# Four bias rows moved from fp32 to three-part bf16 matmuls in a two-layer graph network

## What was changed

Four bias rows (the feed-forward's output, keys and values, the mix output, the gates) enter as one bf16 matmul each, over three partitions. Their loads are broadcast to three partitions. The split into three parts becomes a function: it is called once more ahead of layer 0, and four times in the preparation of layer 1, on VectorE, with a wait of TensorE for it. The load of the feed-forward's output bias counts on the semaphore of the first weights.

```diff
-        b2r = sb("b2r", [1, D])
+        b2r = sb("b2r", [3, D])
-        blh = sb("blh", [3, 3, D], BF16)
+        blh = sb("blh", [3, 4, D], BF16)
+        mbh = sb("mbh", [3, 3 * D + 4], BF16)
...
+            def three_parts(to, b, width, n):
+
+                rest1, rest2, acc = [t[0:3, 0:width] for t in (ty, xs, xls)]
+                mid = x1s[0:3, 0:D // 2].bitcast(BF16)[:, 0:width]
+                dve.tensor_copy(to, b).then_inc(s_bias_parts, 1)
                 dve.wait_ge(s_bias_parts, n + 1)
+                dve.tensor_tensor(rest1, b, to, ALU.subtract).then_inc(s_bias_parts, 1)
+                dve.tensor_scalar(acc, to, ident[0:3, 0:1], None, ALU.mult).then_inc(s_bias_parts, 1)
                 dve.wait_ge(s_bias_parts, n + 3)
                 dve.tensor_copy(mid, rest1).then_inc(s_bias_parts, 1)
                 dve.wait_ge(s_bias_parts, n + 4)
                 dve.tensor_tensor(rest2, rest1, mid, ALU.subtract).then_inc(s_bias_parts, 1)
                 dve.scalar_tensor_tensor(out=acc, in0=mid, scalar=ident[0:3, 1:2], in1=acc, op0=ALU.mult, op1=ALU.add).then_inc(s_bias_parts, 1)
                 dve.wait_ge(s_bias_parts, n + 6)
+                dve.scalar_tensor_tensor(out=to, in0=rest2, scalar=ident[0:3, 2:3], in1=acc, op0=ALU.mult, op1=ALU.add).then_inc(s_bias_parts, 1)
+                dve.wait_ge(s_bias_parts, n + 7)
+            for k in range(4):
+                three_parts(blh[:, k, :], bl[:, k, :] if k < 3 else b2r[:, :], D, 7 * k)
...
             dve.wait_ge(s_prepT, 3)
             dve.tensor_copy(Wg[:, :, D:D + 8], B[4][:, 0:16].rearrange("p (c h) -> p c h", c=KC)).then_inc(s_prep, 1)
             dve.tensor_copy(bqc, B[5][:, 0:KC]).then_inc(s_prep, 1)
+            dve.wait_ge(s_prep, 8)
+            for k, (lo, b) in enumerate(((0, bkv[:, 0:D]), (D, bkv[:, D:2 * D]), (2 * D, b2m), (3 * D, gbr))):
+                three_parts(mbh[:, lo:lo + b.shape[1]], b, b.shape[1], 29 + 7 * k)
             dve.wait_ge(s_scaled, NB + TB)
...
-            pe.wait_ge(s_bias_parts, 22)
+            pe.wait_ge(s_bias_parts, 29)
...
-                    pe.matmul(B[4 + k][0:P, 0:D], ones[:, :], b2r[:, :], start=True, stop=False)
+                    pe.matmul(B[4 + k][0:P, 0:D], onesh[:, :], blh[:, 3, :], start=True, stop=False)
...
             pe.wait_ge(s_prep, 10)
+            pe.wait_ge(s_bias_parts, 57)
...
-                pe.matmul(kv_of(b), ones[:, :], bkv, start=False, stop=True).then_inc(s_proj, 1)
+                pe.matmul(kv_of(b), onesh[:, :], mbh[:, 0:2 * D], start=False, stop=True).then_inc(s_proj, 1)
...
-                    pe.matmul(B[4 + k][0:P, 0:D], ones[:, :], b2m, start=True, stop=False)
+                    pe.matmul(B[4 + k][0:P, 0:D], onesh[:, :], mbh[:, 2 * D:3 * D], start=True, stop=False)
...
-                pe.matmul(psO[0:P, 0:4], ones[:, :], gbr, start=False, stop=True).then_inc(s_gates, 1)
+                pe.matmul(psO[0:P, 0:4], onesh[:, :], mbh[:, 3 * D:3 * D + 4], start=False, stop=True).then_inc(s_gates, 1)
```

More of the change, by code:

```diff
@@ L182, in build @@
         gbias = bigv[0:P, 2320:2320 + D]
-        bkv = bigv[0:1, 2576:2576 + 2 * D]
+        bkv = bigv[0:3, 2576:2576 + 2 * D]
         bq = bigv[0:1, 3088:3088 + D]
-        b2m = bigv[0:1, 3344:3344 + D]
+        b2m = bigv[0:3, 3344:3344 + D]
         b3 = bigv[0:P, 3600:3600 + 5 * D]
@@ L194, in build @@
         dg4 = bigv[0:4, 5420:5424]
-        bmean = bigv[0:1, 5424:5440]
-        gbr = bigv[0:1, 5440:5444]
+        bmean = bigv[0:3, 5424:5440]
+        gbr = bigv[0:3, 5440:5444]
         gl, gx, gr2, ga, gp = [bigv[0:P, 5444 + k * 4 * NB:5444 + (k + 1) * 4 * NB].rearrange("p (b h) -> p b h", b=NB) for k in range(5)]
@@ L442, in _ @@
                 sp.dma_start(bl[:, k, :], I[f"L0_gnn_b{k+1}l"].rearrange("(a d) -> a d", a=1).broadcast_to((3, D))).then_inc(s_sage_w, 16)
+            sp.dma_start(b2r[:, :], I["L0_ffn_b2"].rearrange("(a d) -> a d", a=1).broadcast_to((3, D))).then_inc(s_sage_w, 16)
             sp.dma_start(Wqkv[:, :, :], I["L0_mix_Wqkv"].rearrange("(c p) d -> p c d", p=128)).then_inc(s_mix_w, 16)
@@ L448, in _ @@
             sp.dma_start(b1c[:, :], I["L0_ffn_b1"].rearrange("(c p) -> p c", p=128), allow_slow_non_contiguous=True).then_inc(s_ffn_w, 16)
-            sp.dma_start(b2r[:, :], I["L0_ffn_b2"].rearrange("(a d) -> a d", a=1)).then_inc(s_ffn_w, 16)
             sp.wait_ge(s_runs, 3)
@@ L498, in _ @@
                 to = bq if t == 0 else bkv[:, (t - 1) * D:t * D]
-                sp.dma_start(to.rearrange("p (h e) -> p h e", h=8), bs[t]).then_inc(s_biases, 16)
+                sp.dma_start(to.rearrange("p (h e) -> p h e", h=8), bs[t] if t == 0 else bs[t].broadcast_to((3, 8, 32))).then_inc(s_biases, 16)
             sp.dma_start(gbias, row(I["L1_gnn_bias"]).broadcast_to((P, D))).then_inc(s_biases, 16)
-            sp.dma_start(b2m, row(I["L1_mix_b2"])).then_inc(s_biases, 16)
+            sp.dma_start(b2m, row(I["L1_mix_b2"]).broadcast_to((3, D))).then_inc(s_biases, 16)
             sp.dma_start(b3[:, 0:D], row(I["L1_ffn_sb3"]).broadcast_to((P, D))).then_inc(s_biases, 16)
             sp.dma_start(b3[:, D:5 * D], I["L1_ffn_eb3"].rearrange("(a e) d -> a (e d)", a=1).broadcast_to((P, 4 * D))).then_inc(s_biases, 16)
-            sp.dma_start(gbr, row(I["L1_ffn_gb"])).then_inc(s_biases, 16)
+            sp.dma_start(gbr, row(I["L1_ffn_gb"]).broadcast_to((3, 4))).then_inc(s_biases, 16)
             sp.wait_ge(s_outer, NB // TB + 1)
@@ L785, in _ @@
                 dve.tensor_copy(W, B[6 + k % 2][:, :].rearrange("p (c o) -> p c o", c=KC)).then_inc(s_wT_out, 1)
[L787 to L792, removed]
+            def three_parts(to, b, width, n):
+                rest1, rest2, acc = [t[0:3, 0:width] for t in (ty, xs, xls)]
+                mid = x1s[0:3, 0:D // 2].bitcast(BF16)[:, 0:width]
+                dve.tensor_copy(to, b).then_inc(s_bias_parts, 1)
                 dve.wait_ge(s_bias_parts, n + 1)
-                dve.tensor_tensor(rest1, b, bh, ALU.subtract).then_inc(s_bias_parts, 1)
-                dve.tensor_scalar(acc, bh, ident[0:3, 0:1], None, ALU.mult).then_inc(s_bias_parts, 1)
+                dve.tensor_tensor(rest1, b, to, ALU.subtract).then_inc(s_bias_parts, 1)
+                dve.tensor_scalar(acc, to, ident[0:3, 0:1], None, ALU.mult).then_inc(s_bias_parts, 1)
                 dve.wait_ge(s_bias_parts, n + 3)
@@ L801, in _ @@
                 dve.wait_ge(s_bias_parts, n + 6)
-                dve.scalar_tensor_tensor(out=bh, in0=rest2, scalar=ident[0:3, 2:3], in1=acc, op0=ALU.mult, op1=ALU.add).then_inc(s_bias_parts, 1)
-                n += 7
-                dve.wait_ge(s_bias_parts, n)
+                dve.scalar_tensor_tensor(out=to, in0=rest2, scalar=ident[0:3, 2:3], in1=acc, op0=ALU.mult, op1=ALU.add).then_inc(s_bias_parts, 1)
+                dve.wait_ge(s_bias_parts, n + 7)
+            for k in range(4):
+                three_parts(blh[:, k, :], bl[:, k, :] if k < 3 else b2r[:, :], D, 7 * k)
             dve.memset(onesh[:, :], 1.0).then_inc(s_bias_parts, 1)
@@ L1313, in _ @@
             act.sem_inc(s_scaled, TB)
-            act.wait_ge(s_ffn_w, 4 * 16)
+            act.wait_ge(s_ffn_w, 3 * 16)
             act.wait_ge(s_gathers_done, 3)
@@ L1485, in _ @@
             pe.wait_ge(s_adjT_act, 7)
-            pe.wait_ge(s_sage_w, 9 * 16)
+            pe.wait_ge(s_sage_w, 10 * 16)
             for k in range(6):
@@ L1632, in _ @@
                     pe.sem_inc(s_free[L], 1)
-            pe.wait_ge(s_ffn_w, 4 * 16)
+            pe.wait_ge(s_ffn_w, 3 * 16)
             pe.wait_ge(s_router_out, NB)
```

## The computation

```python
# layer 0, feed-forward over the chosen half of the rows
h = gelu(sel @ w1 + b1)
y = h @ w2 + b2                      # L0_ffn_b2
# layer 1, mix
qkv = x @ w_qkv + b_qkv              # keys and values: normalised per head of 32
out = q @ (k.T @ v / HW)
h = gelu((out + x) @ w1 + b1)
ret = h @ w2 + b2 + x                # L1_mix_b2
# layer 1, experts
gates = softmax(x @ gW + gb)         # L1_ffn_gb
```

## Where the time went without the edit

| | before |
|---|---|
| time, median of 3 | 3109.1 us (3107.07 to 3112.94) |
| the profiled execution | 3116.31 us, its span 3114.6 us |
| mean granted TensorE clock | 0.846 |
| TensorE matmul busy | 2340.2 us (75%), 8755 instructions |
| VectorE busy | 1559.6 us (50%), 4212 instructions |
| ScalarE busy | 373.8 us (12%), 914 instructions |
| GpSimd busy | 1469.8 us (47%), 1514 instructions |

### Its profile

One profiled execution on the slowest core, in us unless ns is written; L12 is line 12 of the kernel. 1 busy time (PEld: TensorE's weight loads), 2 busy tenths in 40 slices (PEclk: granted clock), 3 DMA queues, 4 the chain that ended last, 5 costly groups with the idle time before them and its releaser, 6 DMA issues.

```text
span 3114.6 us, 44810 instructions
## 1 busy us (share of the span) xinstructions
PE 2340.2 (75%) x8755; PEld 1573.2 (51%) x8756; DVE 1559.6 (50%) x4212; ACT 373.8 (12%) x914; POOL 1469.8 (47%) x1514
## 2 busy tenths in 40 slices
PE   3987889947788827877775998887666666666797
PEld 2555566725566615655553664444444444445344
DVE  7883445522344304554459416622566666662455
ACT  0000011210011101111111222320000000002122
POOL 0003777776777776775443003313777756520000
PEclk9998999979899969988887998877777777765888
DMA  3003333334333344332222010002444433310000
GB/s 122 3 0 110 106 110 113 114 111 131 108 114 114 117 132 131 109 104 83 73 62 68 6 29 18 18 6 62 125 124 127 118 99 97 88 43 0 10 15 16
DMA packets 135345, 244.48 MB, mean 78 GB/s; under 512 B 42578, under 2 KB 86498, under 8 KB 135060
## 3 DMA queue, kind: packets, MB, share of 16 engines
q0 software_dynamic: 67200, 185.20, 21.3%
q1 hardware_dynamic: 51278, 41.44, 4.3%
q10 hardware_dynamic: 16832, 17.46, 1.8%
HBM read 224.64 MB, written 19.36 MB: 78 GB/s over the span
## 4 chain that ended last, share of the span: by engine, by line
PE 19%; issue 14%; DVE 12%; POOL 9%; DVEq 4%; DMA 2%; ACT 2%; SPq 2%; POOLq 0%; ACTq 0%
POOL G L619 6%; PE PS L1527 4%; PE PS L1777 3%; PE PS L1831 2%; POOL G L598 2%; DVE bigv L959 1%; DVE oh L1112 1%; DVE bigv L961 1%; PE PS L1844 1%; POOL bigv L607 1%; PE PS L1765 1%; DMA wB<-adj 1%; PE PS L1751 1%; SPq L494 1%; PE PS L1744 1%
## 5 line engine op out<-in xcount | busy, mean ns | idle before, releaser
L598 POOL DMA_INDIRECT G<-tab,idxc x1008 | 964.5, 957 | 429.1 <-issue 283.8
L1527 PE MATMUL PS<-G,oh 128*125 x2232 | 593.2, 416 | 162.7 <-SPq L472 86.6
L1527 PEld LDWEIGHTS PS<-G,oh 128*125 128x125 f32 x2232 | 429.0, 201 | 296.3 <-issue 235.5
L619 POOL DMA_INDIRECT G<-gtab,idx x392 | 421.5, 1075 | 283.0 <-issue 117.6
L851 DVE TENSOR_SCALAR oh<-iota,boff,dstf 128x125 f32<-128x125 f32 x1116 | 328.9, 359 | 429.5 <-PE PS L1527 362.7
L1777 PE MATMUL PS<-bigq,oh 128*125 x976 | 369.6, 543 | 118.8 <-DVE oh L1112 118.8
L1777 PEld LDWEIGHTS PS<-bigq,oh 128*125 128x125 f32 x976 | 247.1, 266 | 182.2 <-issue 130.1
L1463 PE MATMUL PS<-G 128*125 128x512 bf16 (+1 forms) x812 | 172.5, 363 | 49.2 <-DVE G L762 48.2
L607 POOL TENSOR_TENSOR bigv<-bigv 125x512 f32<-125x512 f32 x25 | 36.8, 1472 | 306.1 <-DVE bigv L1016 306.1
L1105 DVE TENSOR_TENSOR bigq<-G,bigq x122 | 149.9, 1229 | 34.5 <-issue 34.2
L1463 PEld LDWEIGHTS PS<-G 128*125 128x125 bf16 x812 | 103.1, 138 | 118.8 <-DVE G L762 66.5
(11 more groups left out here) (374 smaller groups left out, 2956.5 us busy)
## 6 DMA issues: line engine op xcount, KB each, us to landing
G<-tab,idxc POOLq DMA_INDIRECT x1008, 2.7
bigq<-drow SPq DMA_DIRECT2D x98, 125.0 KB
wB<-adj SPq DMA_DIRECT2D x25, 305.2 KB
G<-gtab,idx POOLq DMA_INDIRECT x392, 3.0
tab<-bigx ACTq DMA_DIRECT2D x50, 125.0 KB
xs<-in_x_dram ACTq DMA_DIRECT2D x25, 125.0 KB
gtab<-bigv SPq DMA_DIRECT2D x25, 125.0 KB
st<-gtab ACTq DMA_DIRECT2D x25, 125.0 KB
```

The source lines that it names most:

```text
L598: pool.indirect_dma_start(out=G[:, t, 0:D], out_offset=None, in_=tab[L][:, :], in_offset=bass.IndirectOffsetOnAxis(ap=idxc[:, half, t:t + ...
L619: pool.indirect_dma_start(out=G[:, t % SLOTS, :], out_offset=None, in_=gtab[:, :], in_offset=bass.IndirectOffsetOnAxis(ap=idx[:, t:t + 1], ...
L1527: m = pe.matmul(sums_of(L, b), oh[:, u, :], G[:, ring(q, u), 0:D + 1].rearrange("p a d -> p (a d)"), start=first and u == 0, stop=False, s ...
```

## Measured

New time over old: 0.9879, so faster.

| | before | after |
|---|---|---|
| time, median of 4 | 3111.0 us (3107.07 to 3116.17) | 3072.9 us (3069.87 to 3079.37) |
| ratio | 1 | 0.9879, 95% interval 0.9856 to 0.9902 |
| the profiled execution, its span | 3116.31 us, 3114.6 us | 3069.87 us, 3068.1 us |
| mean granted TensorE clock | 0.846 | 0.854 |
| TensorE matmul busy | 2340.2 us | 2275.9 us |

The kernel is faster by 38.1 us, 1.2%. The two spans differ by 46.5 us, since the profiled execution was the slowest of before and the fastest of after. A stage begins with its first matmul, the key and value stage with its first VectorE operation, the gates with the statistics of the rows ahead of them.

The account below looks back on a forecast made before the run. TensorE was taken to pace feed-forward and mix, TensorE-ScalarE turns the gates, and VectorE, ScalarE and GpSimd keys and values. 3109.1 - 22.5 gains + 12.1 split cost = 3098.7, predicted 3099 us, range 3088 to 3109 us.

Parts of the forecast that it names:

- The costs: Bias splits on VectorE while TensorE idles: 2.7 us ahead of layer 0 plus 9.4 us ahead of keys and values, 12.1 us.
- the mix rows' own passes: Mix stage, paced by TensorE: bias rows at 0.78 us a block fall to some 0.35 us in bf16, a gain of 10 us.
- the other rows: Bias rows outside the mix stage: gains of about 6.5 us in feed-forward, 5 us in gates, 1 us in keys and values.
- The feed-forward term: First feed-forward stage, paced by TensorE: one bf16 instruction replaces two fp32 a block, 25 x 0.26, about 6.5 us gained.
- the spacing of the bf16 form: Feed-forward bias row: of the existing bf16 instruction's 320 ns mean, about 0.24 us was taken as its spacing.
- The fear that a bf16 instruction might cost nearly as much as two fp32 passes: Slower case, bias rows: only some 8 us come back against 12.1, giving 3113 us; slower had chance 0.06.
- The gates' term: Gates' loop, strict ping-pong of TensorE and ScalarE: dropping one 0.36 us pass gives about 0.2 us a block, 5 us.
- The key and value term: Key and value stage, where TensorE waits for VectorE: only 1 us gained, at the loop's edges.
- The four splits ahead of layer 1's first block: VectorE ahead of the key and value stage, TensorE idle: three sets of 2.7 us and one of 1.3, costing 9.4 us.
- The split ahead of layer 0: Fourth VectorE set ahead of layer 0, with TensorE beginning right behind the last one: costs 2.7 us.
- 22.5 us of forecast gains: Sum over four stages: feed-forward about 6.5 us, mix 10, gates 5, keys and values 1.

## Review

### Why the prediction was wrong

It said 3099 us, 10 us less than the 3109 us that it started from, and the kernel took 3073, 38 us less than before. The direction was right and the size was little more than a quarter. The costs and the mix rows' own passes were sized rightly, the other rows somewhat low, and two terms were missing.

The main cause of what was missed is a stage that the change does not touch. The prediction summed only the stages whose instructions change, and left the edge loop at its old time. That is the step that failed first: the loop became 14.7 us shorter. Part of its path are gaps in VectorE's own stream that no other engine causes, and 35 VectorE instructions were added ahead of it. With 35 small writes of no use added to the kernel before, and nothing else, the edge stage took 646.7 us in place of 661.1 and 658.3 in two traces of the kernel before, and the whole kernel 12.7 us less by the medians, 16 by the ratio of 0.9948. With the splits kept and all rows in fp32 the kernel took 0.9985 of its old time: the splits paid for themselves. That the shift of the stream shortens the loop is shown by this; why this place suits it is open. The Trainium skill's page "Runtime: NRT & Kernel Launch", section "Instruction fetch mechanics", says that the sequencer fetches instructions in blocks ahead of time, and that a taken branch whose target lies outside the window waits for a DMA. Such a fetch on each of the loop's 122 trips does not fit this trace: the queues of kind "instruction" moved 35 packets in the whole run before and 36 after.

The second missing term is the clock in the mix stage. The prediction gave that stage 10 us, from the bias rows' busy time alone, with the clock left as it was. The rows' own passes gave 9.4 us (25 blocks of 1.68 - 1.31 us), so the term was right as far as it went. The stage gained 18.6 us, as the mean granted clock rose from 0.83 to 0.95, that is, TensorE spent less of it at 1.2 GHz. With the mix row alone put back to fp32 the stage took 85.5 us at 0.87 and the kernel about 17 us more, by the ratios of 0.9935 and 0.9879. In all five kernels with the fp32 row of one partition the clock was 0.83 to 0.89 there, in the three without it 0.95 to 0.97. Of the 18.6 us, 9.4 are the shorter rows, and the other 9.2 came with the clock. An fp32 row of full depth, 1.29 us a block with its matmuls in place of 1.68, left the clock at 0.97. Whether depth or time is what matters was not separated.

The feed-forward term was 6.5 us and measured 8.6 (214.5 to 216.2 us with fp32 rows, 206.0 to 207.6 with bf16). What was mis-sized is the spacing of the bf16 form, put at 0.24 us everywhere. In the mix stage, where each row stands alone between deep matmuls, it is right (0.25 us, and 0.62 for the fp32 pair). In the feed-forward stage the rows of four blocks stand together, and 4.2 us over 25 blocks is 0.17. The fear that a bf16 instruction might cost nearly as much as two fp32 passes rested on its mean duration of 320 ns, and a duration with overlap is not a price.

The gates' term was 5 us and measured 7.8 (78.7 or 78.8 us with fp32 rows in four kernels, 70.9 with bf16 in four). That TensorE and ScalarE take strict turns there was read rightly. Dropping a pass gave 0.31 us a block and not 0.2: TensorE runs at a clock of 0.50 in all of that stage, where the fp32 pair took 0.58 us from its start to its end and the bf16 row takes 0.26.

The key and value term, 1 us at the stage's two ends, measured 4.7. TensorE waited there for VectorE, as was said (24.1 us before, 43.8 after). But with fp32 rows and the 35 small writes the stage already took 182.6 in place of 186.2 us, against 181.5 in the changed kernel. So about 1 us is left for the rows, and the rest belongs to the first missing term.

The cost side held. Splitting the biases into bf16 parts was expected to cost 12.1 us. The four splits ahead of layer 1's first block were forecast at 9.4 us and cost 9.4 (6.6 to 16.0 us). Moved to where VectorE is idle, they left a preparation of 5.1 us and a kernel of ratio 0.9846. The split ahead of layer 0 made TensorE wait 2.7 us more, as forecast.

In sum: 22.5 us of forecast gains were about 27 by the same mechanisms (8.6 + 9.4 + 7.8 + 1), and to them came about 9 us of clock and 15 to 18 us of instruction placement. Less the 12 us of cost this is 39 to 42 us. The two profiled executions differ by 46.5 us and the medians by 38.1.

### What to carry to other kernels

Compare all stages of two traces, also those without a changed instruction: adding or removing instructions ahead of a loop moves its place in the engine's stream, and where idle time ended by "issue" lies on the loop's path, that alone can be worth 2% of the stage. Before crediting a change with a gain, run the old kernel with the same number of useless instructions on that engine, and look in the trace whether they are there: empty ones had left the program here, small writes had not. In a stage that TensorE paces at a mean clock below 1, price a shortened shallow matmul twice, once by its own spacing and once by the clock that may come back; and take the spacing from one start to the next in a place like the new one, not from the mean duration.

### What the runs showed of the hardware

A one-partition fp32 matmul in a stream of deep ones is dearer than a deep one. Among fp32 matmuls of 128 partitions, with 256 columns and the full clock, a block with the bias row one partition deep took 1.68 us, and one with the row 128 partitions deep 1.29 us. The Trainium skill's page "TensorE: Matmul & The Clock Gate", section "Why this matters for your kernels", says that a single matmul of 32 partitions takes the same time as one of 128. That may hold for the instruction by itself, which no run here measured, nor a depth of 32. In a stream that changes between depths of 1 and 128 the measurement here says otherwise, by 0.39 us a block. TensorE's weight loads show a part of it: a gap of 0.33 us stands ahead of the shallow row's load, fp32 or bf16, and another of 0.33 us behind the fp32 one; with the deep row there is neither. In the kernel before, and then with the row of full depth:

```profile
2079.81 0.72 PEld L1751 LDWEIGHTS PS<-wA,bigq 128*125 128x125 f32 x4 [0.33 <-issue]
2080.86 0.29 PEld L1749 LDWEIGHTS PS<-bigv,ones 1*125 1x125 f32 x2 [0.33 <-issue]
...
2086.69 0.40 PEld L1756 LDWEIGHTS PS<-bigv,dg 128*125 128x125 f32 x2
2087.12 0.83 PEld L1758 LDWEIGHTS PS<-wA,bigq 128*125 128x125 f32 x4
```

The granted clock fell to its lower level in the middle of a stage that kept TensorE busy but for one wait of 0.85 us in each group of about 10 us. It did so once or twice in each of the five kernels with the one-partition fp32 row (mean 0.83 to 0.89), and not in the three without (0.95 to 0.97). The feed-forward stage with the same kind of row, four of them together, kept its clock at 1.00.

The edge loop's speed depends on its place in VectorE's stream: 661.1 and 658.3 us at the old place, and 646.0 to 648.8 us at 35 or 36 places further on, in six kernels. No other place was tried.
